# A top-k threshold search with one of its three counts on ScalarE instead of VectorE

**Profiler page.** One profiled execution on the slowest core, in us unless ns is written; L12 is line 12 of the kernel. 1 busy time (PEld: TensorE's weight loads), 2 busy tenths in 40 slices (PEclk: granted clock), 3 DMA queues, 4 the chain that ended last, 5 costly groups with the idle time before them and its releaser, 6 DMA issues. The chain is left out here.

```text
span 1252.4 us, 19707 instructions
## 1 busy us (share of the span) xinstructions
PE 1143.5 (91%) x6507; PEld 567.8 (45%) x6507; DVE 857.6 (68%) x1893; ACT 702.6 (56%) x885; POOL 520.0 (42%) x544
## 2 busy tenths in 40 slices
PE   4799999999999998769997599999999999787998
PEld 1444444444444485358983122222222223446896
DVE  6466566666666555864425999999999995485441
ACT  3677777787787715312215266766777767531221
POOL 0066656656656700337862013223312311135884
PEclk9999999999999998879999599999999999797999
DMA  4001001001001010416754431322222130223765
GB/s 124 1 7 25 18 24 40 18 24 34 24 24 35 19 35 2 171 58 175 188 112 88 88 64 27 73 55 47 57 52 61 42 52 1 84 90 92 196 168 121
DMA packets 54603, 81.90 MB, mean 65 GB/s; under 512 B 18520, under 2 KB 36316, under 8 KB 53404
## 3 DMA queue, kind: packets, MB, share of 16 engines
q1 hardware_dynamic: 42392, 70.83, 21.1%
q0 software_dynamic: 10944, 8.92, 4.8%
q10 hardware_dynamic: 1192, 1.19, 0.3%
HBM read 55.34 MB, written 11.67 MB: 54 GB/s over the span
## 5 line engine op out<-in xcount | busy, mean ns | idle before, releaser
L1777 ACT ACTIVATE at_PR<-psum 128x1024 f32<-128x1024 f32 x256 | 248.0, 1021 | 123.3 <-PE psum L2006 123.0
L1845 DVE TENSOR_REDUCE at_MX<-psum 128x1 f32<-128x512 f32 x468 | 300.9, 685 | 11.0 <-PE psum L1988 6.6
L1714 POOL TENSOR_TENSOR at_PR<-at_PR,at_FAC 128x512 f32<-128x512 f32 x64 | 81.2, 1268 | 293.4 <-ACT at_PR L1777 293.4
L486 ACT ACTIVATE PR<-psum 128x1024 f32<-128x1024 f32 x144 | 141.0, 1026 | 82.1 <-PE psum L770 75.2
L770 PE MATMUL psum<-Q,K 64*128 64x512 f32 (+3 forms) x768 | 143.5, 502 | 1.2 <-ACT PR L486 1.2
L491 ACT ACTIVATE PR<-PR 128x1024 f32<-128x1024 f32 x144 | 144.5, 1062 | 0.0
L782 PE MATMUL psum<-PR,V 128*64 128x512 f32 (+3 forms) x768 | 139.7, 495 | 0.1
L2006 PE MATMUL psum<-at_QS,at_KS 122*128 122x512 bf16 x512 | 136.0, 387 | 2.2 <-DVE at_MX L1841 1.6
L2024 PE MATMUL psum<-at_PR,at_VG 128*32 128x512 f32 x1024 | 137.0, 608 | 0.0
L463 POOL TENSOR_SCALAR_AFFINE_SELECT PR<-PR 128x256 f32<-128x256 f32 (+1 forms) x112 | 58.1, 533 | 167.4 <-ACT PR L491 167.3
L1397 PE MATMUL psum<-moe_XGT,moe_WE 128*128 128x256 f32 x512 | 124.3, 388 | 0.6 <-ACT moe_XGT L1110 0.6
(11 more groups left out here) (238 smaller groups left out, 1629.4 us busy)
## 6 DMA issues: line engine op xcount, KB each, us to landing
moe_WE<-in_c_We SPq DMA_DIRECT2D x32, 768.0 KB
XB<-at_r_dram SPq DMA_DIRECT2D x32, 256.0 KB, 3.8
at_QS<-at_SPL SPq DMA_DIRECT2D x72, 64.0 KB
at_KS<-at_SPL SPq DMA_DIRECT2D x72, 64.0 KB
at_KS<-in_c_krows SPq DMA_DIRECT2D x8, 384.0 KB
moe_rows_dram<-XNS SPq DMA_DIRECT2D x2, 1152.0 KB, 10.4
moe_spare_dram<-moe_zeros SPq DMA_DIRECT2D x2, 1024.0 KB, 13.0
moe_sum_dram<-XB SPq DMA_DIRECT2D x2, 1024.0 KB, 3.8
```

What stands on the lines that cost most here:

```text
L486: act.activation(PR[u][:, :, :], S[(b + u) % 2][:, :, :], ACT.Tanh, scale=SCALE0 / CLAMP).then_inc(z.clamped, 1)
L1714: pool.tensor_tensor(pr, pr, FAC[:, 4 * (s // 2):4 * (s // 2) + 4, :], ALU.mult).then_inc(z.factored, 1)
L1777: act.activation(PR[:, gu % PRS, 2 * r:2 * r + 2, :].rearrange("p h n -> p (h n)"), g.psum[:, 2 * r * BANK:(2 * r + 2) * BANK], ACT.Exp).t ...
L1845: dve.tensor_reduce(MX[:, 4 * (2 * pair + c % 2) + I % 4, khalf:khalf + 1], bank(("max", c))[:, :], AX, ALU.max).then_inc(z.reduced, 1)
```

**Timings so far.**

| what | before |
|---|---|
| time, median of three | 1258.41 us |
| time of the profiled execution | 1254.24 us |
| span of that execution | 1252.4 us |
| TensorE busy | 1143.5 us (91%) |
| VectorE busy | 857.6 us (68%) |
| ScalarE busy | 702.6 us (56%) |
| GpSimd busy | 520.0 us (42%) |
| first search: first count to last candidate | 504.3 to 537.5 us |
| second search: first count begins | 1091.95 us |
| 16 matmuls of the shared down projection (line 1327) in one step | 2.03 us |
| one Gelu or copy of the shared expert (lines 1090, 1094) | 1.02 us |
| granted TensorE clock, 499 to 507.9 us / 510.1 to 538 us | 0.50 / 1.00 |

**Task.**

```python
logits = flat_x @ gate_w.T
scores = jax.nn.softmax(logits, axis=-1).T          # (16 experts, 2048 tokens)
topk_weight, topk_idx = jax.lax.top_k(scores, C)    # C = 256
xg = flat_x[topk_idx]
...
flat_out = jnp.zeros_like(flat_x).at[topk_idx.reshape(-1)].add(eo.reshape(-1, d))
out = flat_out.reshape(b, s, d)
sg = hidden_states @ Sg.T
su = hidden_states @ Su.T
shared = jax.nn.gelu(sg, approximate=False) * su @ Sd.T
return out + shared
```

**Patch.** Of the three candidates the one of twice the unit is now counted on ScalarE, by the sum of signs of (score + negated candidate), with the scores' lowest bit set so that no sign is zero. Half that sum plus 128 times 8 chunks is the count, so TensorE gets a matrix of halves, a constant product that opens each sum (`lifted`), and two products behind it. Scores are scaled by 2 to the 26th. The first step has a fourth count, on VectorE. The shared expert's first two input matmuls go ahead of the transposes that feed the search; the later ones go two and one per step in turn; down projections go one whole block per even step; the last block comes behind the search. Each ScalarE operation of the shared expert follows a sign count of a set step. GpSimd's products wait for other steps than before.

```diff
@@ gpsimd
-                    pool.wait_ge(z.stepped, o + 5)
+                    pool.wait_ge(z.stepped, (3, 4, 6, 7, 9, 10, 11, 12)[o])
@@ scalar
+                gelu_at, copy_at, half_at = {3: 1, 5: 2, 8: 3}, {1: 0, 4: 1, 7: 2, 9: 3}, {11: 0, 13: 1}
+                shared_gelu(0)
+                act.wait_ge(z.odd, 1)
+                for i in range(SEARCH_STEPS):
+                    act.wait_ge(z.stepped, i + 1)
+                    with nc.allow_low_precision(reason="even integers up to 256"):
+                        act.activation(junk[:, TRIES - 1, :], S3[:, :], ACT.Sign, bias=cand[:, TRIES - 1:TRIES].bitcast(F32),
+                                       accum_out=cnt[:, TRIES - 1:TRIES]).then_inc(z.acted, 1)
+                    if i in gelu_at:
+                        shared_gelu(gelu_at[i])
+                    if i in copy_at:
+                        shared_copy(copy_at[i])
+                    if i in half_at:
+                        shared_half(half_at[i])
+                shared_half(2)
+                shared_half(3)
@@ vector
-                ch(dve.tensor_copy(S2[:, :], ps[3][:, 0:CW]))
+                ch(dve.tensor_scalar(S2[:, :], ps[3][:, 0:CW], 2.0 ** LIFT, None, ALU.mult))
                 for i in range(SEARCH_STEPS):
                     dve.wait_ge(z.stepped, i + 1)
-                    for k in range(TRIES):
+                    for k in range(TRIES - 1):
                         last = dve.tensor_scalar(junk[:, k, :], S2[:, :], cand[:, k:k + 1].bitcast(F32), 0.0, ALU.is_ge,
                                                  ALU.add, accum_out=cnt[:, k:k + 1])
+                        if i == 0 and k == 0:
+                            dve.tensor_scalar(S3[:, :].bitcast(I32), S2[:, :].bitcast(I32), 1, None, ALU.bitwise_or).then_inc(z.odd, 1)
+                    if i == 0:
+                        last = dve.tensor_scalar(junk[:, TRIES, :], S2[:, :], 2.0, 0.0, ALU.is_ge, ALU.add,
+                                                 accum_out=cnt[:, TRIES:TRIES + 1])
                     last.then_inc(z.counted, 1)
@@ tensor
+                for o in range(2):
+                    shared_in(o)
+                pe.wait_ge(z.permuted, 1)
+                for q in range(2):
+                    mm = pe.transpose(ps[3][:, q * P:(q + 1) * P],
+                                      SC[:, q, :], g.ident[:, :])
+                mm.then_inc(z.turned2, 1)
+                def lifted(i):
+
+                    pe.matmul(totals(i), g.half[:, :], g.offset[:, 0:TRIES + (i == 0)], start=True, stop=False,
+                              skip_group_check=True)
+
+                lifted(0)
                 for i in range(SEARCH_STEPS):
+                    pe.wait_ge(z.acted, i + 1)
+                    pe.matmul(totals(i)[:, TRIES - 1:TRIES], g.half[:, :], cnt[:, TRIES - 1:TRIES], start=False, stop=False,
+                              skip_group_check=True)
                     pe.wait_ge(z.counted, i + 1)
-                    pe.matmul(ps[3][:, 256:256 + TRIES], same[:, :], cnt[:, :], start=True, stop=True).then_inc(z.totalled, 1)
+                    if i == 0:
+                        pe.matmul(totals(i)[:, TRIES:TRIES + 1], same[:, :], cnt[:, TRIES:TRIES + 1], start=False, stop=False,
+                                  skip_group_check=True)
+                    pe.matmul(totals(i)[:, 0:TRIES - 1], same[:, :], cnt[:, 0:TRIES - 1], start=False, stop=True,
+                              skip_group_check=True).then_inc(z.totalled, 1)
+                    if i + 1 < SEARCH_STEPS:
+                        lifted(i + 1)
+                    k = (i - 9) // 2
                     if i < 9:
-                        for o in range(inputs[i], inputs[i + 1]):
+                        for o in range(2 + (3 * i + 1) // 2, 2 + (3 * i + 4) // 2):
                             shared_in(o)
...
+                    elif i % 2:
                         if i == 9:
                             pe.wait_ge(z.doubled, 1)
                         shared_x(k)
...
                     else:
-                        shared_down(k + 1, 0, 4)
+                        shared_down(k, 0, 4)
...
+                shared_x(3)
+                shared_down(3, 0, 2)
                 pe.wait_ge(z.onehot, 3)
...
+                shared_down(3, 2, 4)
```

More of the change, by code:

```diff
@@ L925 @@
 TRIES = 2 ** DIGIT - 1
+MULTIPLES, SIGN = np.array([1, 3, 2]), np.int64(-2 ** 31)
+LIFT = 26
 A16 = 16
@@ L958, in stage_experts @@
     z.masked, z.copied, z.copied2, z.written = (sem(n + "_" + x) for x in "masked copied copied2 written".split())
-    z.resummed, z.table, z.kept = (sem(n + "_" + x) for x in "resummed table kept".split())
+    z.resummed, z.table, z.kept, z.acted, z.odd = (sem(n + "_" + x) for x in "resummed table kept acted odd".split())
     rows_dram = nc.dram_tensor(f"{n}_rows_dram", [TOK, ROW], F32).ap()
@@ L979, in stage_experts @@
         SC = sb("SC", [P, 2, E1 * NCH])
-        S2, junk, zeros = sb("S2", [P, CW]), sb("junk", [P, TRIES, CW]), sb("zeros", [P, CW])
+        S2, junk, zeros = sb("S2", [P, CW]), sb("junk", [P, TRIES + 1, CW]), sb("zeros", [P, CW])
+        S3 = sb("S3", [P, CW])
         gt, eq, pre, pre_eq = (sb(x, [P, CW]) for x in ("gt", "eq", "pre", "pre_eq"))
         cand, cx, xx = sb("cand", [P, TRIES], I32), sb("cx", [P, TRIES], I32), sb("xx", [P, 1], I32)
-        enough, digit = sb("enough", [P, TRIES]), sb("digit", [P, 1])
-        cnt, cnt2 = sb("cnt", [P, TRIES], BF16), sb("cnt2", [P, 2], BF16)
+        enough, digit = sb("enough", [P, TRIES + 1]), sb("digit", [P, 1])
+        cnt, cnt2 = sb("cnt", [P, TRIES + 1], BF16), sb("cnt2", [P, 2], BF16)
         POS = sb("POS", [P, 2, E1, NCH], I32)
@@ L1008, in stage_experts, with totals @@
         spreads = [ps[f % 2][:, BANK // 2:BANK // 2 + 2 * PART] for f in range(QUARTERS)]
+        def totals(i):
+            return ps[2 + i % 2][:, CW:CW + (TRIES + 1 if i == 0 else TRIES)]
         lists = [ps[f % 2][0:A16 * PART, 0:A16 * PART] for f in range(QUARTERS)]
@@ L1087, in _, with shared_gelu @@
                 act.activation(twice[:, :], g.ident[:, :], ACT.Copy, scale=2.0).then_inc(z.doubled, 1)
-                for k in range(4):
+                def shared_gelu(k):
                     act.wait_ge(z.sharedg, k + 1)
@@ L1091, in _, with shared_copy @@
                                    ACT.Gelu).then_inc(z.sharedgelu, 1)
+                def shared_copy(k):
                     act.wait_ge(z.sharedu, k + 1)
@@ L1094, in _, with shared_half @@
                     act.activation(SU[:, k % 2, :], g.psum[:, 6 * BANK:8 * BANK], ACT.Copy).then_inc(z.shareducopy, 1)
-                for k in range(4):
+                def shared_half(k):
                     act.wait_ge(z.shareddown, k + 1)
@@ L1136, in _ @@
                 for k in range(TRIES):
-                    last = dve.memset(cand[:, k:k + 1], (k + 1) << (DIGIT * (SEARCH_STEPS - 1)))
+                    value = int(MULTIPLES[k]) << (DIGIT * (SEARCH_STEPS - 1))
+                    last = dve.memset(cand[:, k:k + 1], value if k < TRIES - 1 else value - 2 ** 31)
                 last.then_inc(z.stepped, 1)
@@ L1166, in _ @@
                     dve.wait_ge(z.totalled, i + 1)
-                    dve.tensor_scalar(enough[:, :], ps[3][:, 256:256 + TRIES], float(CAP), 0.0, ALU.is_ge, ALU.add,
+                    dve.tensor_scalar(enough[:, 0:TRIES + (i == 0)], totals(i), float(CAP), 0.0, ALU.is_ge, ALU.add,
                                       accum_out=digit[:, :]).then_inc(z.ranked, 1)
@@ L1298, in _ @@
                     mm.then_inc(z.logits, 1)
[L1299 to L1303, removed]
                 def shared_in(o):
@@ L1330, in shared_down @@
                         mm.then_inc(z.shareddown, 1)
-                inputs = [0, 1, 2, 4, 6, 8, 10, 12, 14, 16]
+                for o in range(2):
[9 more added lines that the diff above has]
+                lifted(0)
                 for i in range(SEARCH_STEPS):
+                    pe.wait_ge(z.acted, i + 1)
+                    pe.matmul(totals(i)[:, TRIES - 1:TRIES], g.half[:, :], cnt[:, TRIES - 1:TRIES], start=False, stop=False,
+                              skip_group_check=True)
                     pe.wait_ge(z.counted, i + 1)
-                    pe.matmul(ps[3][:, 256:256 + TRIES], same[:, :], cnt[:, :], start=True, stop=True).then_inc(z.totalled, 1)
+                    if i == 0:
[6 more added lines that the diff above has]
+                    k = (i - 9) // 2
                     if i < 9:
-                        for o in range(inputs[i], inputs[i + 1]):
+                        for o in range(2 + (3 * i + 1) // 2, 2 + (3 * i + 4) // 2):
                             shared_in(o)
-                        continue
-                    k = (i - 9) // 3 * 2
-                    if i % 3 == 0:
+                    elif i % 2:
                         if i == 9:
@@ L2158, in build @@
         g.same, g.lower = sb("same", [P, P], BF16), sb("lower", [P, P], BF16)
```

(10 more changed lines are left out.)

**Estimate beforehand.** A serial loop of VectorE counts, TensorE sums and VectorE picks bounds the kernel. Per stage 5.8 - 1.4 - 0.9 - 0.3 - 0.3 = 2.9 us, 5.8 us for both: 1252.6 us, range 1247.5 to 1256.5 us.

**Outcome.** Change in run time: -0.39%.

The changed kernel takes 1253.78 us (median of 15 runs, 1251.15 to 1258.81); the kernel before took 1259.14 us beside it (15 runs, 1255.02 to 1266.4). The ratio of the runs is 0.9961, with a 95% interval of 0.9948 to 0.9975: 4.9 us less, between 3.1 and 6.5 us.

The account below looks back on a forecast made before the run.

Parts of the forecast that it names:

- The free step: Search loop: with one of three counts off VectorE a step takes about 1.8 us; 14 such steps give 5.8 us per stage.
- Two input products don't fit the step, 0.2 us in each of seven: TensorE in the search: two shared input products take 1.96 us against 1.8 us; about seven steps lose 1.4 us.
- ScalarE's copy or Gelu makes the next sign count late, three times 0.3 us: ScalarE in the search: a 1.02 us copy or Gelu awaiting a step's second product delays the next sign count.
- The first step's fourth count and bit operation, 0.3 us more: First step of each search: a fourth count and the bit operation cost 0.3 us.
- The search starts 0.3 us later, behind two input products at the low clock: Ahead of the transposes: two products of 2.05 us each against some 3.3 us of idle delay the search 0.3 us.
- 2.6 us, 1.4 + 0.9 + 0.3: Forecast losses per search: 1.4 us for two products, 0.9 us for late sign counts, 0.3 us for the first step.
- the 5.8 us of the forecast: Whole kernel: the forecast gain for both stages, 2.9 us per stage after the losses.
- The way to a slower kernel, two table loads around each Gelu: ScalarE between sign counts: two loads of 1.28 us per Gelu visit, some 8 us per stage, time about 1269 us.

**Why the prediction was right, and where its terms were not.**

The forecast was 1252.6 us, in 1247.5 to 1256.5 us, with 0.82 for faster; 1253.78 us was measured, a ratio of 0.9961 (0.9948 to 0.9975).

The main cause: one of three counts of 0.4 us left a serial loop of 30 steps in all. A step that nothing else holds, the free step below, went from 2.21 to 1.81 us. With the sign count, and TensorE's and GpSimd's work in the places of the kernel before, the kernel reached 0.9955 (0.9935 to 0.9975) of the time before, as much as with the whole change; with their new places and all three counts on VectorE it took 1.0012 (0.9993 to 1.0031) of it.

- **The free step.** Said: about 1.8 us, as ScalarE's count of some 0.6 us ends before VectorE's two. Measured: 1.81 us, with 0.51 us for the count and 0.19 us for its accumulator. Right. Fifteen steps at that rate would have given 6.0 us per search (15 x 0.40); 2.51 and 1.89 us came.
- **Two input products don't fit the step, 0.2 us in each of seven.** This term was too large: 1.4 us a search were forecast, some 0.7 us came. With GpSimd's products cut to 8 columns the steps behind two products took 1.88 to 1.90 us at full clock, 0.08 us over the free step, and those behind a down projection 1.96 us, 0.15 us over. The 1.96 us that the profile gives for two products hold a modelled end which the next matmul doesn't wait for.
- **ScalarE's copy or Gelu makes the next sign count late, three times 0.3 us.** Not seen at full clock in the changed kernel: the sign count starts with VectorE's first count or up to 0.16 us later, and ends before the second. The mechanism itself is real where the first Gelu comes inside the search: with the old places of TensorE's and GpSimd's work its table load of 1.28 us and the Gelu made the next sign count 0.85 us late, and the fourth step of the first search took 2.39 us. The change puts that Gelu ahead of the search.
- **The first step's fourth count and bit operation, 0.3 us more.** That step took 2.37 and 2.39 us against 2.22 us: 0.16 us.
- **The search starts 0.3 us later, behind two input products at the low clock.** From the stage's begin to the first count it took 0.30 us more in the second stage and 0.25 us less in the first, where the clock was at 1.00 when the transposes came and they took 0.39 us instead of 0.69 us.
- **Missed: GpSimd holds VectorE's XOR.** GpSimd multiplies the shared expert's halves in eight products of 1.27 us a search, and seven of them begin with a step. The XOR, which prepares the next candidates, then lasts about 0.6 us instead of 0.16 us, until the product is over, and the sum is read behind it. Steps behind one product on TensorE lose 0.15 us by it. With GpSimd's products cut to 8 columns the searches were 1.00 and 0.97 us shorter from the third step on. With three counts ahead of the XOR the product was nearly over when it came: in the kernel before the XOR's median was 192 ns and its largest 200 ns. So the shorter step uncovered this wait. The Trainium skill, "SBUF — State Buffer", section "SBUF: two separate sides", says that a VectorE instruction with two SBUF inputs and a GpSimd instruction that reads SBUF exclude each other for a whole instruction; the trace agrees, 0.59 us for the XOR beside a product, while the counts, with one such tensor and a scalar operand, kept their spacing of 0.40 us.
- **Missed: two products on TensorE meet the low clock in the first steps.** I counted the low clock for the products ahead of the search only. The pair behind the first sum took 3.14 us in the first search, at a granted clock of 0.77 and then 0.50, and the second step 3.08 and 3.69 us: 1.27 and 1.88 us over the free step, the largest loss. It also made ScalarE's first copy late, so that GpSimd's first product began in mid-step and the third step took 2.25 us. With one product in each of the first three steps the second step took 1.82 and 1.97 us and the searches 29.34 and 29.50 us.

So the total came out near by errors that cancel in part, which is luck. Against fourteen free steps the first search lost 3.1 us: 0.16 us in the first step, 1.27 us in the second by the low clock, 1.0 us to GpSimd's products, and 0.7 us to TensorE's work at full clock. The second lost 3.8 us. I had written 2.6 us, 1.4 + 0.9 + 0.3, the greater part of it for other reasons. By the traces the two stages gave 4.4 us against the 5.8 us of the forecast; the runs say 4.9 us, between 3.1 and 6.5 us.

- **The way to a slower kernel, two table loads around each Gelu.** It did not come about: Sign ran between Gelu and copies with one table load per search, as many as before.

What also matters is where GpSimd's products start. With the sign count and TensorE's old places, but products started when the copy ended, the kernel took 1258.31 us against 1256.94 us, a ratio of 0.9997 (0.9979 to 1.0016), and no gain was left; with each product moved to the begin of a step it took 1252.78 us against 1256.20 us, a ratio of 0.9955 (0.9935 to 0.9975). At the begin of a step most of the product lies beside the counts, which it doesn't hold; in mid-step it holds the XORs, for up to 1.26 us. The starts that gave the gain back are those of the kernel before, so the change's own new waits for GpSimd go with its new places for TensorE and ScalarE and are no source of the gain.

Open: the whole-kernel times can't tell the changed kernel from the one with single products in the first three steps, although its searches are 1.2 and 1.6 us shorter. The 16 experts took between 92.6 and 94.0 us in the stages of all eight traces. In the first stage of the changed kernel's trace they took 1.2 us more than before, with the clock at 0.50 from 551.6 to 557.6 us; in the kernel before it was at 0.50 from 554.1 to 556.1 us and at 0.67 in the next 2 us. I read that spread as the reason, but it was only argued.

**What to carry to other kernels.**

When a serial loop across engines gets shorter, list what runs beside it and ended just before the critical instruction: its end is now the wait. Give another engine's work a start at which it overlaps the long instructions that it doesn't hold, not the tiny ones that carry the chain. And price matmuls in the first microseconds of a stage at the low clock, putting one where two will fit later.

**What the runs showed of the hardware.**

- A VectorE XOR of 128x3 numbers, 156 ns of work, lasted up to 1.26 us beside a GpSimd product of 128x512, each time until the product's end; a count of 128x256 with one tensor input was not held.
- The granted clock rose to 1.00 at 503.5 us after two input products and was back at 0.50 from 507.15 to 509 us, behind 1.6 us (504.3 to 505.9 us) in which TensorE had been busy for 0.17 us. In the second stage of the same execution the pair behind the first sum took 3.76 us, at the low clock throughout. The Trainium skill, "TensorE: Matmul & The Clock Gate", part 1, says that the throttled state is the default and activity releases it; the windows agree, with 0.50 after idle time and 1.00 behind a busy stretch, but the same code met the rise at different places in its two stages.
- Sign needed no table load of its own here: with Gelu and copies between 30 sign counts the two searches had one load of 1.28 us each, ahead of the first Gelu. Where three sign counts ran before that Gelu, the load came with the Gelu, and none came for the sign counts before or behind it.
